# A third chunk of gate and up moved to the seven-product scheme; adapter masks in ScalarE's copies, second adapter rows by GpSimd's transfers

## The chip, the cores and the metric

One core of a Trainium2 chip. The metric is the device time in microseconds of one execution of the program; the profile is of one execution, in microseconds from its first instruction (ns where marked).

## The reference, cut to what matters

x has 8 samples of 128 tokens and 512 features, float32. The change touches the first half of the first layer, a gated feed-forward with low-rank adapters chosen for each sample:

```python
def lora_add(base, inp, A, B):
    Ab, Bb = A[layer_idx][lora_indices], B[layer_idx][lora_indices]
    t = einsum('bri,bni->bnr', Ab, inp)
    return base + einsum('bor,bnr->bno', Bb, t) * SCALE
gate = lora_add(x @ W_gate.T, x, A_gate, B_gate)      # F = 1376, rank 16
up   = lora_add(x @ W_up.T,   x, A_up,   B_up)
act  = silu(gate) * up
down = lora_add(act @ W_down.T, act, A_down, B_down)
```

Behind it come an int8 layer with a residual, and a second layer of routed adapters; the change does not touch them.

## The kernel before, in words

**Precision.** Every float32 operand is split into a high part (a copy to fp32r by ScalarE, `high`) and a rest (the difference, by VectorE, `rest`, L793). A product is three matmuls: high·high, high·low, low·high (L1236 to L1238).

**Tiling.** Features lie in partitions. The 1024 tokens are two halves of 512 columns. F is cut into 11 chunks of 128 (the last padded). A *plain* chunk c (`plain_main`, c < PLAIN = 3) takes, for each half, gate and up over four slices of 128 features: 4 x 2 x 3 = 24 matmuls of 128x512. The other chunks treat (up, gate) x (two halves of the features) x (two halves of the tokens) as 2x2 blocks and use seven block products instead of eight, each of 2 x 3 = 6 matmuls (`block_product`): A11, S1, A12, S2, S3, A22, S4. They need sums of the weights (`sum_w`, three operations on VectorE, then `split_s`) and four sums of the inputs, T1 to T4 (`sum_t`, `split_t`, tiles TF, TXH, TXL), and copies between banks by ScalarE (`seed` X to Y, `take_u2`, `take_u3`) and additions by VectorE (`add_u4`, `up_1`). X, Y, Z are PSUM banks 0, 1, 2. `PLAIN_BANKS` gives the banks of the plain chunks; (0,1) has 0 and 1, (1,1) has 2 and 3.

**Adapters.** `t_gu` computes t for a half, high rows in partitions 0 to 63 of a bank, low rows in 64 to 127. `low_t` (ScalarE, L437) copies the low rows to TB, `mask_t` (VectorE, L832) adds the two and multiplies by the pair mask into TM. `rhs_gu` makes RGU, high part in one block of 32 rows, rest in another, and `copy_r` (ScalarE, L447) fills the other block with the high part again. The adapter weights BGU are split the same way by `split_b`; their second rows come for chunks 0 and 1 from a second ScalarE copy (semaphore b_twice), for later chunks from a transfer by GpSimd's queue (`copy_b`, L387). Adapter matmuls are `lora` (96 rows, 256 columns, L1256), eight for a chunk in either scheme.

**Order.** Each engine's order is written out by hand. TensorE: chunk 0 half 0, (1,0), t_gu of both halves, (0,1), (1,1), the adapters of those four, chunk 2 (both halves, then adapters), then `for c in range(PLAIN, FC)` (L1377) one chunk by seven products with the down products of earlier chunks between: three of them, items 0, 1, 2, at the first turn, one afterwards. A down item is `down_a` (2 matmuls) and `down_main` (12), and needs its weights and its act split (`split_wd`, `split_act0`). ScalarE and VectorE run lists of the same steps (from L530 and L900); each waits in place, so what stands behind a waiting step waits too. silu(c, h) writes the one tile sil of its half, so the next silu of that half waits for the product act(c, h) of VectorE that reads it (`act_done`). SP's queue loads weights in a fixed order, GpSimd's the second half of x and the transfers of `copy_b`.

## Time and profile before

| | us |
|---|---|
| runs shown (3), median | 300.17 (300.16 to 300.95) |
| the profiled execution | 300.37 |
| its span, first to last instruction | 298.6 |
| TensorE matmul busy | 293.6, 98%, 1376 matmuls |
| VectorE, ScalarE, GpSimd busy | 207.7, 154.5, 8.6 |
| granted TensorE clock, mean | 1.0 of full |

A busy time on TensorE is modelled: matmuls are pipelined, a row's length is longer than the distance to the next. So distances between starts are read, and idle times come from the waits. On the other engines a length is that of the instruction, and the next one may start a tenth before its end. The columns of a timeline are start, length, engine, line, operation, out<-in, shapes, count of merged instructions, and in brackets the idle time before and what ended it.

### The profile page before, as it was taken

The page shows a single profiled execution, that of the slowest core. Times are in us where ns is not written, and L with a number is a line of the kernel's source. Part 1 is how long each engine was busy: PE and PEld are TensorE (multiplying, and loading weights), DVE is VectorE, ACT ScalarE, POOL GpSimd, SP SyncE. Part 2 cuts the span into 40 slices and gives each one's busy share as a digit, 9 for nine tenths or more (in the row PEclk, how much of TensorE's full clock was granted, in tenths as well). Part 3 has the DMA queues.
Part 4 walks back from the last instruction along what each step waited for, and adds up shares of the span by engine and source line. Part 5 has one row for each costly group of instructions (what it writes and reads, how often), then busy time and mean ns, then how long its engine had stood idle before and what let it go on. Part 6 is the DMA issues. An engine that isn't in the chain of part 4 may idle for free.

```text
span 298.6 us, 4217 instructions
## 1 busy us (share of the span) xinstructions
PE 293.6 (98%) x1376; PEld 243.0 (81%) x1376; DVE 207.7 (70%) x408; ACT 154.5 (52%) x276; POOL 8.6 (3%) x21
## 2 busy tenths in 40 slices
PE   8999999999999999999999999999999999999995
PEld 6898887888888888888888878788889987788784
DVE  1589899736676675857546688767867959738764
ACT  4579958515455665455455664657514766122210
POOL 1400000000000000000000000000000000000000
PEclk9999999999999999999999999999999999999999
DMA  6826523421231303040111756410000000000016
GB/s 193 265 78 179 177 73 103 143 53 61 82 100 42 125 18 127 15 124 23 31 37 70 257 234 205 186 33 2 0 0 0 3 0 2 0 0 0 1 39 244
DMA packets 13511, 24.84 MB, mean 83 GB/s; under 512 B 2994, under 2 KB 6466, under 8 KB 13106
## 3 DMA queue, kind: packets, MB, share of 16 engines
q1 hardware_dynamic: 12658, 22.24, 22.5%
q0 software_dynamic: 832, 2.33, 3.1%
q8 instruction: 11, 0.18, 0.2%
q14 instruction: 10, 0.08, 0.1%
HBM read 21.29 MB, written 2.10 MB: 78 GB/s over the span
## 4 chain that ended last, share of the span: by engine, by line
PE 90%; DVE 5%; ACT 3%; issue 2%; POOL 0%; ACTq 0%; DVEq 0%; POOLq 0%
PE bank L1236 24%; PE bank L1237 23%; PE bank L1238 23%; PE bank L1480 4%; PE bank L1256 3%; PE bank L1481 2%; PE bank L1343 2%; PE bank L1309 2%; PE bank L1308 2%; DVE act L868 1%; PE bank L1492 1%; PE bank L1251 1%; PE bank L1250 1%; PE bank L1331 1%; PE bank L1350 1%
## 5 line engine op out<-in xcount | busy, mean ns | idle before, releaser
L1236 PE MATMUL bank<-PH,WSH 128*128 128x512 f32 x88 | 34.6, 394 | 0.3 <-ACT bank L399 0.2
L1237 PE MATMUL bank<-PL,WSH 128*128 128x512 f32 x88 | 34.5, 392 | 0.0
L1238 PE MATMUL bank<-PH,WSL 128*128 128x512 f32 x88 | 34.3, 389 | 0.0
L1236 PE MATMUL bank<-TXH,WSH 128*128 128x512 f32 x64 | 25.0, 391 | 0.0
L1237 PE MATMUL bank<-TXL,WSH 128*128 128x512 f32 x64 | 25.0, 391 | 0.0
L1238 PE MATMUL bank<-TXH,WSL 128*128 128x512 f32 x64 | 24.9, 389 | 0.0
L1236 PEld LDWEIGHTS bank<-PH,WSH 128*128 128x128 f32 x88 | 16.6, 188 | 3.7 <-ACT bank L399 0.6
L1238 PEld LDWEIGHTS bank<-PH,WSL 128*128 128x128 f32 x88 | 16.5, 188 | 3.6
L399 ACT ACTIVATE A0H<-act 128x512 fp32r<-128x512 f32 x11 | 6.9, 630 | 23.5 <-DVE act L877 22.0
L462 ACT ACTIVATE sil<-bank 128x512 f32<-128x512 f32 x22 | 12.8, 594 | 11.9 <-PE bank L1256 11.7
L1237 PEld LDWEIGHTS bank<-PL,WSH 128*128 128x128 f32 x88 | 16.6, 189 | 2.8
L399 ACT ACTIVATE PH<-XF 128x512 fp32r<-128x512 f32 x16 | 9.3, 624 | 16.6 <-PE bank L1238 11.8
L1237 PE MATMUL bank<-A0L,WDH 128*128 128x512 f32 x44 | 17.2, 391 | 0.0
L1238 PE MATMUL bank<-A0H,WDL 128*128 128x512 f32 x44 | 17.2, 390 | 0.0
L793 DVE TENSOR_TENSOR WSL<-w_sum,WSH 128x1024 fp32r<-128x1024 f32 (+2 forms) x10 | 11.2, 1118 | 8.6 <-ACT WSH L399 8.5
L1236 PE MATMUL bank<-A0H,WDH 128*128 128x512 f32 x44 | 17.1, 390 | 0.0
L399 ACT ACTIVATE snap<-bank 128x512 f32<-128x512 f32 x16 | 9.6, 598 | 13.3 <-PE bank L1238 13.3
L1256 PEld LDWEIGHTS bank<-RGU,BGU 96*128 96x128 f32 x88 | 14.1, 190 | 2.1
L793 DVE TENSOR_TENSOR BGU<-b_raw,BGU 32x1024 fp32r<-32x1024 f32 x11 | 13.4, 1215 | 2.0 <-ACT BGU L399 1.9
L1256 PE MATMUL bank<-RGU,BGU 96*128 96x256 f32 x88 | 14.8, 283 | 0.0
L873 DVE TENSOR_TENSOR bank<-bank,snap 128x512 f32<-128x512 f32 x8 | 5.6, 699 | 12.7 <-ACT snap L399 12.7
L1238 PEld LDWEIGHTS bank<-TXH,WSL 128*128 128x128 f32 x64 | 12.0, 188 | 2.6
(238 smaller groups left out, 755.7 us busy)
## 6 DMA issues: line engine op xcount, KB each, us to landing
wd_raw<-in_w_dn SPq DMA_DIRECT2D x20, 256.0 KB, 2.9
w_raw<-in_w_gu SPq DMA_DIRECT2D x9, 512.0 KB, 3.4
out_t<-XF SPq DMA_DIRECT2D x8, 256.0 KB, 2.2
v_raw<-in_l_v SPq DMA_DIRECT2D x1, 1792.0 KB, 8.2
s_raw<-in_l_s SPq DMA_DIRECT2D x1, 1536.0 KB, 6.2
b_raw<-in_b_gu SPq DMA_DIRECT2D x88, 16.0 KB, 1.7
BGU<-BGU POOLq DMA_DIRECT2D x9, 128.0 KB, 2.2
XF<-in_x SPq DMA_DIRECT2D x4, 256.0 KB, 5.1
```

The lines of the kernel that those rows point to most:

```text
L399: return nc.scalar.activation(dst, src, ACT.Copy)
L462: nc.scalar.activation(sil[h][:, :], gate[:, :], ACT.Silu).then_inc(sil_done[h], 1)
L793: return nc.vector.tensor_tensor(dst, src, f32(hi), ALU.subtract)
L1236: nc.tensor.matmul(bank, wh, mh, start=start, stop=False, skip_group_check=True)
L1237: nc.tensor.matmul(bank, wh, ml, start=False, stop=False, skip_group_check=True)
L1238: return nc.tensor.matmul(bank, wl, mh, start=False, stop=stop, skip_group_check=True)
L1256: last = nc.tensor.matmul(bank[:, p * QT:(p + 1) * QT], BGU[c % 2][:, 2 * h + p, g * P:(g + 1) * P], RGU[:, h, 2 * g + p, :], start=False, ...
L1308: nc.tensor.matmul(bank[:, :], ADN[n % 4][:, :, :].rearrange("p a m -> p (a m)"), hi[:, :], start=(f == 0), stop=(f == FC - 1), skip_group ...
L1309: nc.tensor.matmul(bank[0:64, :], ADN[n % 4][:, 0, :], lo[:, :], start=False, stop=(f == FC - 1), skip_group_check=True).then_inc(tdn_done, 1)
L1343: nc.tensor.matmul(PB[3][:, :], idle[:, 0:P], idle[:, :], start=True, stop=True)
L1480: nc.tensor.matmul(one[:, 0:CUT], w, v[:, 0:CUT], start=first, stop=final, skip_group_check=True)
L1481: last = nc.tensor.matmul(two[:, 0:ZN - CUT], w, v[:, CUT:ZN], start=first, stop=final, skip_group_check=True)
```

## The change

PLAIN goes from 3 to 2, so chunk 2 is made by seven products; its three sums of weights, their split, and the products' copies and additions come with it, and the first turn of the loop carries two down items instead of three. TensorE now makes the adapters of half 1 first, then of half 0. The mask is applied by `low_t` (two copies with the mask as scale, one for each sample of a pair) and by `mask_t` (two scalar_tensor_tensor: high rows times mask plus TB), in place of an addition and a multiplication. The second rows of BGU for chunks 0 and 1 and all of RGU's are now transfers by GpSimd's queue (`copy_b(0)`, `copy_r(0)`, `copy_b(1)`, `copy_r(1)`, six in all), and the ScalarE copies are gone. The lists of ScalarE and VectorE are put in a new order around it.

```diff
--- before.py
+++ after.py
@@ -57,13 +57,13 @@
...
-PLAIN = 3
+PLAIN = 2
 A11, A12, A22, S3, S1, S2, S4 = range(7)
...
-PLAIN_BANKS = {(0, 0): (4, 5), (1, 0): (6, 7), (0, 1): (0, 1), (1, 1): (2, 3), (2, 0): (4, 5), (2, 1): (6, 7)}
+PLAIN_BANKS = {(0, 0): (4, 5), (1, 0): (6, 7), (0, 1): (0, 1), (1, 1): (2, 3)}
 ITEMS = HALVES * FC
...
@@ -224,8 +224,8 @@
         warm_zero, idle_zero = sems("warm_zero", "idle_zero")
...
         w0_hi, w0_lo, w_hi, w_lo, s_part, s_sum, s_hi, s_lo = sems("w0_hi", "w0_lo", "w_hi", "w_lo", "s_part", "s_sum", "s_hi", "s_lo")
-        t_done, t_low, t_sum, t_masked, r_hi, r_lo = sems("t_done", "t_low", "t_sum", "t_masked", "r_hi", "r_lo")
-        b_copy, r_copy, w_free, b_twice = [sem("b_copy0"), sem("b_copy1")], sem("r_copy"), sem("w_free"), sem("b_twice")
+        t_done, t_low, t_masked, r_hi, r_lo = sems("t_done", "t_low", "t_masked", "r_hi", "r_lo")
+        b_copy, r_copy, w_free = [sem("b_copy0"), sem("b_copy1")], [sem("r_copy0"), sem("r_copy1")], sem("w_free")
         tx_sum, tx_hi, tx_lo = sems("tx_sum", "tx_hi", "tx_lo")
...
         p1_done, seeded, u2_done, s2_done, u3_done, s3_done, u4_done, up0_done, z_done, u1_done = sems(
@@ -262,6 +262,10 @@
         def a_tile(b, which):
...
+
+        def of_sample(ap, b):
+            return ap.rearrange("p (u b n) -> p u b n", u=2, b=2)[:, :, b, :]
+
         def a_of(b):
...
@@ -304,7 +308,6 @@
             def load_b(c):
...
                     sp.wait_ge(b_lo, c - 1)
-                    sp.wait_ge(b_twice, min(c - 1, 2))
                 for b in range(B):
...
                     sp.dma_start(b_raw[row:row + RANK, b // 2, :], b_gu[bass.DynSlice(who[b], 1), c].rearrange("a r n -> r (a n)")).then_inc(b_in[c % 2], 16)
@@ -345,7 +348,6 @@
             load_w(4)
...
             sp.wait_ge(r_lo, 4)
-            sp.wait_ge(r_copy, 2)
             for h in range(HALVES):
...
                     sp.dma_start(bd_raw[RANK * j:RANK * j + RANK, h, :],
@@ -389,6 +391,16 @@
                 r, other = b_first(c), 2 * PAIR - b_first(c)
...
+            def copy_r(h):
+                pool.wait_ge(r_hi, 2 * h + 2)
+                for g in range(2):
+                    r, other = g * PAIR, PAIR - g * PAIR
+                    pool.dma_start(RGU[other:other + PAIR, h, 2 * g:2 * g + 2], RGU[r:r + PAIR, h, 2 * g:2 * g + 2]).then_inc(r_copy[h], 16)
+
+            copy_b(0)
+            copy_r(0)
+            copy_b(1)
+            copy_r(1)
             for c in range(2, FC):
...
@@ -428,27 +440,23 @@
                 act.wait_ge(b_in[c % 2], 16 * B * (c // 2 + 1))
...
                     act.wait_ge(gate_done[1], c - 1)
+                if c in (2, 3):
+                    act.wait_ge(gate_done[0], c - 1)
                 r = b_first(c)
                 high(BGU[c % 2][r:r + PAIR], b_raw[r:r + PAIR]).then_inc(b_hi, 1)
-                if c < 2:
-                    other = 2 * PAIR - r
-                    high(BGU[c % 2][other:other + PAIR], b_raw[r:r + PAIR]).then_inc(b_twice, 1)
...
                 act.wait_ge(t_done, h + 1)
-                high(TB[h][:, :], TGU[h][2 * PAIR:4 * PAIR, :]).then_inc(t_low, 1)
+                act.wait_ge(cst_in, 16)
+                for b in range(2):
+                    last = nc.scalar.activation(of_sample(TB[h][:, :], b), of_sample(TGU[h][2 * PAIR:4 * PAIR, :], b), ACT.Copy, scale=pair_mask[2 * PAIR:4 * PAIR, b:b + 1])
+                last.then_inc(t_low, 1)
...
                     high(RGU[r, h, 2 * g:2 * g + 2], TM[h][r, :]).then_inc(r_hi, 1)
-
-            def copy_r(h):
-                for g in range(2):
-                    r, other = g * PAIR, PAIR - g * PAIR
-                    last = high(RGU[other:other + PAIR, h, 2 * g:2 * g + 2], TM[h][r:r + PAIR, :])
-                last.then_inc(r_copy, 1)
...
                 act.wait_ge(tx_sum, t + 1)
@@ -510,7 +518,6 @@
...
                 act.wait_ge(r_lo, 4)
-                act.wait_ge(r_copy, 2)
                 act.wait_ge(bd_in, 16 * 2 * HALVES)
...
@@ -542,36 +549,36 @@
             rhs_gu(0)
...
             split_b(1)
+            split_t(T1)
             rhs_gu(1)
             split_w(2)
-            copy_r(0)
-            copy_r(1)
-            split_t(T1)
+            split_s(2)
+            split_t(T2)
+            silu(0, 1)
+            silu(1, 1)
+            split_b(2)
+            seed(2)
+            split_t(T3)
             silu(0, 0)
-            silu(0, 1)
-            split_b(2)
             silu(1, 0)
-            silu(1, 1)
-            split_t(T2)
+            split_act0(0)
+            split_wd(0)
+            silu(2, 0)
+            split_act0(1)
+            split_wd(1)
+            take_u2(2)
+            split_t(T4)
             split_w(3)
+            take_u3(2)
             split_s(3)
             split_b(3)
-            split_t(T3)
-            split_act0(0)
-            split_wd(0)
-            split_act0(1)
-            split_wd(1)
-            split_t(T4)
-            silu(2, 0)
-
-            for c in range(PLAIN, FC):
+
+            for c in range(PLAIN + 1, FC):
                 more = c + 1 < FC
-                if c > PLAIN:
-                    split_act0(c - 1)
+                split_act0(c - 1)
                 silu(c - 1, 1)
                 seed(c)
-                if c > PLAIN:
-                    split_wd(c - 1)
+                split_wd(c - 1)
                 if more:
...
                 else:
@@ -584,9 +591,6 @@
                     split_wd(FC - 1)
...
                 take_u3(c)
-                if c == PLAIN:
-                    split_act0(2)
-                    split_wd(2)
                 if more:
...
                 else:
@@ -814,6 +818,8 @@
                 i = c - PLAIN
...
                 dve.wait_ge(s_lo, c)
+                if not i:
+                    dve.wait_ge(w_lo, PLAIN)
                 nc.vector.tensor_tensor(w_sum[:, 0:2, :], w_raw[:, 0:1, :].to_broadcast([P, 2, QT]), w_raw[:, 1:4:2, :], ALU.subtract).then_inc(s_part, 1)
...
                 nc.vector.tensor_tensor(w_sum[:, 2, :], w_raw[:, 1, :], w_sum[:, 1, :], ALU.subtract).then_inc(s_part, 1)
@@ -831,11 +837,10 @@
...
                 dve.wait_ge(t_low, h + 1)
-                nc.vector.tensor_tensor(TB[h][:, :], TGU[h][0:2 * PAIR, :], TB[h][:, :], ALU.add).then_inc(t_sum, 1)
-                dve.wait_ge(t_sum, h + 1)
-                nc.vector.tensor_tensor(TM[h][:, :].rearrange("p (u b n) -> p u b n", u=2, b=2), TB[h][:, :].rearrange("p (u b n) -> p u b n", u=2, b=2),
-                                        pair_mask[0:2 * PAIR].rearrange("p (u b) -> p u b", u=2).unsqueeze(3).to_broadcast([2 * PAIR, 2, 2, P]),
-                                        ALU.mult).then_inc(t_masked, 1)
+                for b in range(2):
+                    last = nc.vector.scalar_tensor_tensor(of_sample(TM[h][:, :], b), of_sample(TGU[h][0:2 * PAIR, :], b), pair_mask[0:2 * PAIR, b:b + 1],
+                                                          of_sample(TB[h][:, :], b), ALU.mult, ALU.add)
+                last.then_inc(t_masked, 1)
...
                 dve.wait_ge(t_masked, h + 1)
@@ -927,40 +932,40 @@
             mask_t(1)
...
             rhs_gu(1)
+            sum_t(T2)
+            sum_w(2)
+            sum_t(T3)
             split_w(2)
-            sum_t(T2)
-            sum_t(T3)
+            split_t(T1)
+            split_s(2)
+            act_plain(0, 1)
+            act_plain(1, 1)
+            split_b(2)
+            split_t(T2)
             act_plain(0, 0)
-            act_plain(0, 1)
-            split_t(T1)
-            split_b(2)
             act_plain(1, 0)
-            act_plain(1, 1)
+            split_act0(0)
+            split_wd(0)
+            split_t(T3)
             sum_t(T4)
+            split_act0(1)
+            split_wd(1)
+            add_u4(2)
+            split_t(T4)
             sum_w(3)
             split_w(3)
-            split_t(T2)
+            act_0(2)
+            up_1(2)
             split_s(3)
             split_b(3)
-            split_t(T3)
-            split_act0(0)
-            split_wd(0)
-            split_t(T4)
-            split_act0(1)
-            split_wd(1)
-            act_plain(2, 0)
-
-            for c in range(PLAIN, FC):
+
+            for c in range(PLAIN + 1, FC):
                 more = c + 1 < FC
-                if c > PLAIN:
-                    split_act0(c - 1)
-                    act_1(c - 1)
-                else:
-                    act_plain(2, 1)
+                split_act0(c - 1)
+                act_1(c - 1)
                 if more:
                     sum_w(c + 1)
-                if c > PLAIN:
-                    split_wd(c - 1)
+                split_wd(c - 1)
                 if more:
...
                 else:
@@ -971,9 +976,6 @@
                 else:
...
                     split_wd(FC)
-                if c == PLAIN:
-                    split_act0(2)
-                    split_wd(2)
                 if more:
...
                 else:
@@ -1268,12 +1270,9 @@
...
                 pe.wait_ge(b_lo, c + 1)
-                if c < 2:
-                    pe.wait_ge(b_twice, c + 1)
-                else:
-                    pe.wait_ge(b_copy[c % 2], 16 * (c // 2))
+                pe.wait_ge(b_copy[c % 2], 16)
                 pe.wait_ge(r_lo, 2 * h + 2)
-                pe.wait_ge(r_copy, h + 1)
+                pe.wait_ge(r_copy[h], 32)
                 gate, up = (PB[n] for n in PLAIN_BANKS[c, h])
...
                 lora(gate, c, h, 0).then_inc(gate_done[h], 1)
@@ -1359,20 +1358,12 @@
             t_gu(0)
...
             plain_main(0, 1)
-            pe.wait_ge(t_sum, 2)
+            pe.wait_ge(t_masked, 2)
             plain_main(1, 1)
+            plain_lora(0, 1)
+            plain_lora(1, 1)
             plain_lora(0, 0)
-            plain_lora(0, 1)
             plain_lora(1, 0)
-            plain_lora(1, 1)
-            pe.wait_ge(s_lo, 3)
-            pe.wait_ge(w_lo, 3)
-            pe.wait_ge(act_done[0], 1)
-            plain_main(2, 0)
-            pe.wait_ge(act_done[0], 2)
-            plain_main(2, 1)
-            plain_lora(2, 0)
-            plain_lora(2, 1)
...
                 i = c - PLAIN
@@ -1393,7 +1384,7 @@
                 pe.wait_ge(seeded, i + 1)
...
                 pe.wait_ge(b_lo, c + 1)
-                pe.wait_ge(b_copy[c % 2], 16 * (c // 2))
+                pe.wait_ge(b_copy[c % 2], 16 * (c // 2 + 1))
                 lora(Y, c, 0, 0).then_inc(gate_done[0], 1)
...
                     pe.wait_ge(tx_lo, T2 + 1)
@@ -1401,15 +1392,13 @@
                 n = items[0]
...
                 down_a(n)
-                if not i:
-                    pe.wait_ge(act_done[0], 3)
                 down_o(n, 0)
...
                 if not i:
-                    pe.wait_ge(act_done[1], 3)
+                    pe.wait_ge(act_done[0], 2)
                 down_main(n, range(1, KD)).then_inc(dn_done, 1)
```

## Rows read from the trace of the kernel before

**Rows 1.** Page, part 1: busy us, share of the span, instructions.
```profile
PE 293.6 (98%) x1376; PEld 243.0 (81%) x1376; DVE 207.7 (70%) x408; ACT 154.5 (52%) x276; POOL 8.6 (3%) x21
```

**Rows 2.** Waits of TensorE, whole run: us in total, times, longest.
```profile
PE bank L1236 <- ACT bank L399: 0.2, 1, 0.2
```

**Rows 3.** Timeline of TensorE: start us, length us, line, tiles, count.
```profile
27.34 0.39 PE L1236 MATMUL bank<-PH,WSH 128*128 128x512 f32 x1
...
32.78 2.08 PE L1256 MATMUL bank<-RGU,BGU 96*128 96x256 f32 x16
34.93 0.47 PE L1236 MATMUL bank<-PH,WSH 128*128 128x512 f32 x1
...
45.89 1.12 PE L1256 MATMUL bank<-RGU,BGU 96*128 96x256 f32 x8
46.85 0.40 PE L1236 MATMUL bank<-PH,WSH 128*128 128x512 f32 x1
...
49.37 0.39 PE L1238 MATMUL bank<-TXH,WSL 128*128 128x512 f32 x1
49.95 0.50 PE L1236 MATMUL bank<-PH,WSH 128*128 128x512 f32 x1 [0.20 <-ACT bank L399]
```

**Rows 4.** Timeline of ScalarE, same columns.
```profile
20.19 0.60 ACT L399 ACTIVATE TB<-bank 64x512 f32<-64x512 f32 x1 [2.14 <-PE bank L1251]
...
33.47 1.08 ACT L462 ACTIVATE sil<-bank 128x512 f32<-128x512 f32 x2 [0.38 <-PE bank L1256]
34.44 1.04 ACT L399 ACTIVATE BGU<-b_raw 32x1024 fp32r<-32x1024 f32 x1
```

**Rows 5.** ScalarE's forms by duration: count, busy us, mean ns, idle before.
```profile
L399 ACT ACTIVATE MSF<-bank 128x256 f32<-128x256 f32 x8 | 3.1, 387 | 5.2 <-PE bank L1481 5.2
```

**Rows 6.** VectorE's forms by duration, same columns.
```profile
L1037 DVE SCALAR_TENSOR_TENSOR XF<-bank,cst,XF 128x512 f32<-128x512 f32 x8 | 6.0, 748 | 5.6 <-PE bank L1238 5.6
```

**Rows 7.** Timeline of VectorE, columns as for TensorE.
```profile
20.89 0.68 DVE L834 TENSOR_TENSOR TB<-bank,TB 64x512 f32<-64x512 f32 x1 [0.80 <-ACT TB L399]
...
22.32 1.22 DVE L793 TENSOR_TENSOR BGU<-b_raw,BGU 32x1024 fp32r<-32x1024 f32 x1
23.57 1.40 DVE L793 TENSOR_TENSOR RGU<-TM,RGU 32x512 fp32r<-32x512 f32 x2
...
29.11 1.30 DVE L793 TENSOR_TENSOR WSL<-w_raw,WSH 128x256 fp32r<-128x256 f32 x2
30.32 1.22 DVE L858 TENSOR_TENSOR TF<-XF,TF 128x1024 f32<-128x1024 f32 x1
31.45 1.22 DVE L858 TENSOR_TENSOR TF<-XF 128x1024 f32<-128x1024 f32 x1
34.09 1.29 DVE L868 TENSOR_TENSOR act<-sil,bank 128x512 f32<-128x512 f32 x2 [1.42 <-ACT sil L462]
...
40.13 0.69 DVE L817 TENSOR_TENSOR w_sum<-w_raw 128x512 f32<-128x512 f32 x1
...
41.66 0.95 DVE L793 TENSOR_TENSOR WSL<-w_raw,WSH 128x768 fp32r<-128x768 f32 x1
42.52 1.22 DVE L793 TENSOR_TENSOR TXL<-TF,TXH 128x1024 fp32r<-128x1024 f32 x1
43.66 1.22 DVE L793 TENSOR_TENSOR WSL<-w_sum,WSH 128x1024 fp32r<-128x1024 f32 x1
...
47.30 0.68 DVE L793 TENSOR_TENSOR A0L<-act,A0H 128x512 fp32r<-128x512 f32 x1
...
48.03 0.69 DVE L793 TENSOR_TENSOR WDL<-wd_raw,WDH 128x512 fp32r<-128x512 f32 x1
```

**Rows 8.** Timeline of GpSimd: issue of one transfer.
```profile
35.77 0.52 POOL L390 DMA_DIRECT2D BGU<-BGU  x1 [23.20 <-ACT BGU L399]
```

**Rows 9.** Tile BGU, 15 to 70 us: its transfers, issue to landing.
```profile
DMA to landing us min/median/max: 2.2/3.5/4.1
```

**Rows 10.** Tile w_raw, 20 to 60 us: its loads, issue to landing.
```profile
DMA to landing us min/median/max: 3.3/3.5/5.7
```

## The prediction

> **What bounds the kernel now.** I began with the busy shares: TensorE is busy 98% of the span [rows 1]. A busy share of modelled matmuls can hide gaps, so the list of who TensorE waited for came next. Once it has begun, it is shown waiting once in the whole run, 0.2 us, for a ScalarE copy [rows 2]. So every matmul taken away should come off the end, and every new wait of TensorE lands on it in full. Then I read TensorE's timeline for its pace. The 24 matmuls of one plain half start at 27.34 and the adapters' behind them at 32.78 [rows 3]: 5.44 / 24 = 0.227 us each, whatever the modelled length of 0.39. Eight adapter matmuls take 46.85 − 45.89 = 0.96, 0.12 each, so the sixteen from 32.78 would be over at 34.70; chunk 2 begins at 34.93, 0.23 late. At chunk 3 the matmul after the one at 49.37 was due at 49.60 and came at 49.95, 0.35 late [rows 3]. The first matmul after each gap is also 0.1 us long for its kind (0.47, 0.50). Today's waits around the change thus come to 0.23 + 0.35 + 2 × 0.1 = 0.8 us.
>
> Last I read the other two engines between 18 and 50 us, since they feed all this. VectorE has one gap there, 1.42 us ahead of its first product at 34.09 [rows 7], and runs without one from there past 48 us. It is the engine to count.
>
> **Removed from TensorE.** A plain chunk is 2 halves × 24 main matmuls = 48; a chunk by seven products is 7 × 2 × 3 = 42. Adapter matmuls stay at eight. Six fewer at 0.227 is **−1.36 us**. Nothing else is taken from TensorE, and up to 32.78 its order is as it was; its wait ahead of 27.34, now for the mask of half 1, is met by 25.7 as counted below. What the seven products need is another matter: today chunk 2 needs only its own halves of weights, ready before 31 us, and act(0,0). Now its first product takes bank 0, so needs act(0,1), and then sums of weights, T1, T2, the adapter transfer and, some 7 us in, the split of the first down weights. All of that used to have until 46.85 or later.
>
> **ScalarE.** Gone: two second adapter copies (about 1.05 each, as the one at 34.44 [rows 4]) and four of 32x512 in copy_r. These were behind nobody's wait at their old places, but ScalarE sat ahead of VectorE's steps. New: the adapter mask in low_t, two copies of 64x256 from PSUM in place of one of 0.60 [rows 4]. The trace has no copy with a scale from memory; bounds are 0.387, a plain one of 256 columns [rows 5], and 0.60, the one of 512. I take 0.49 halfway, as the operand should not be free. With 0.1 overlap between two (the two silus from 33.47 run 1.08, to 34.55, and the copy behind them starts at 34.44 [rows 4]) a pair takes 0.88: t_low comes at 21.07. Of an ACTIVATE the Trainium skill (ScalarE: Activation LUTs, section What ACT_TABLE_LOAD costs) says that each pointer operand adds about 93 ns; by that it would be 0.387 + 0.093 = 0.48 and the sum the same within 0.02; by the bare row, 0.2 less.
>
> **VectorE, first deadline.** Today a mask costs two operations, from 20.89 to 22.32 = 1.43 [rows 7]. Now: two SCALAR_TENSOR_TENSORs of 64x256. At 512 columns this form takes 0.748 [rows 6] against 0.68 for a TENSOR_TENSOR, so for half the columns 0.748 − 0.26 = 0.49 (1024 columns take 1.22 and 512 take 0.69, so 256 are worth 0.26). A pair takes 0.9. From t_low, step by step, each up to the start of the next: mask 21.1 to 22.0; split_b(0) waits for ScalarE's copy (20.19 + 0.8 + 1.05 = 22.1) and takes 1.25 (22.32 to 23.57); two RGU rests 1.43; mask 0.9; split_b(1) 1.25; RGU rests 1.43. That is 22.1 + 6.26 = **28.35**, against 29.11 today [rows 7]. (The weights that sum_w(2) reads were there for split_w(2) at 29.11 today.) From there, where today stand split_w(2), two sums and a gap, the new order has six things ahead of act(0,1): sum_t(T2) 1.13 (30.32 to 31.45), sum_w(2) 1.53 (40.13 to 41.66), sum_t(T3) 1.13, split_w(2) 0.86 (41.66 to 42.52), split_t(T1) 1.14 (42.52 to 43.66) and split_s(2), of equal size, 1.14 [rows 7]: 6.93. So act(0,1) starts at 35.3, ends at 36.0, and TensorE follows 0.15 behind it, as today (34.09 + 0.68 to 34.93): **36.1** instead of 34.70, a wait of **1.4**. silu(0,1) is no help or hindrance; it is done about 34.1.
>
> **Second deadline.** There is one sil tile for each half, so silu(1,1) waits for act(0,1) and split_b(2) stands behind it on ScalarE: silu 36.05, split_b(2) 36.55 to 37.6. VectorE meanwhile: act(1,1) at 36.7, split_b(2) 37.65 to 38.9, split_t(T2) to 40.05, act(0,0) to 40.75, then again a silu of 0.6 that had to wait, act(1,0) 41.4 to 42.0, split_act0(0) 0.60, adapter and WDL, which from 47.30 end at 48.72 [rows 7]: 1.42. wd_lo(0) is done at **43.4**. TensorE, started at 36.1, would reach down_a(0) after three products, two adapter matmuls and a product: 36.1 + 0.1 + 4 × 1.36 + 0.24 = 41.9. That is a second wait of **1.5**, wherever it shows. The third, small: take_u2 stands on ScalarE behind split_act0(1), split_wd(1) and silu(2,0), and gives S3 up to 0.2; I take 0.15, bounds 0 and 0.3. Behind that, two whole down items are TensorE's cover (24 down matmuls and 4 adapter ones, 6.4 us), and split_t(T4), sum_w(3) and split_w(3) are done by 51.2, 3.7 us before chunk 3. From there the loop is the steady one.
>
> **The transfers.** GpSimd's queue had nothing before 35.77; it now issues six transfers at 0.52 each [rows 8] as their copies end, the last by 28.8, so nothing of it delays copy_b(2). They land in 2.2 to 4.1 us [rows 9]: RGU of half 1 by about 32.8, and gate(0,1) is needed only by 34.7. The one that counts is copy_b(2), issued at 37.65: its landing at 39.9 to 41.8 meets a TensorE that wants it at 40.3, but down_a(0) waits to 43.4 anyway, and 41.8 + 0.24 + 1.36 = 43.4. It costs nothing on its own up to 4.1, and beyond that all of it. The Trainium skill (DMA: Bandwidth & Descriptors, section Anatomy of one DMA — SWDGE (gpsimd) path) fits such a transfer at about 2.0 us + bytes / 436 GB/s, some 2.3 us for these 128 KB, twice the ScalarE copy that it replaces; by it copy_b(2) would land at 39.95 and the sum would not move, and the rows hold that only for the best. SP's queue loses two waits. Its load_w(3) now waits for VectorE's w_lo(3), due at 28.35 + 1.13 + 1.53 + 1.13 + 0.95 = 33.1, and loads stand behind it; what they bring is first wanted by split_b(3) and sum_w(3), past 48 us, far more than the 5.7 of the longest such load [rows 10].
>
> **Sum.** New waits 1.4 + 1.5 + 0.15, restarts 3 × 0.1, less 0.8 of today, less 1.36: **+1.2 us**. Span 298.6 to 299.8; the profiled execution, 300.37, to 301.6. It lies 0.2 over the median of the runs shown, 300.17, so against that **301.4**. Bounds of the parts: the masks at their cheapest (0.39, and 0.42, the 0.69 of 512 columns less 0.26) take 0.4 off, restarts at nothing 0.3, VectorE's second chain without its two waits for silus 1.0; the masks at their dearest (0.60 and 0.75, the forms of 512) add 0.7. A difference under 0.3% (0.9 us) is not told from none here.
>
> **Rivals.**
> 1. *Only the first wait stays.* If the silu of (1,1) and (1,0) do not hold VectorE, the second wait falls to about 0.5 and the whole to +0.2 (300.4). For it: ScalarE is otherwise light there. Against: the single sil tile is in the code, and 0.6 + wake-up twice is what the row at 33.47 shows. Chance 0.20, from −0.9 to +0.8.
> 2. *Covered: faster.* Place: VectorE ahead of act(0,1). If that product is done by 34.6, 1.4 us sooner than I count, TensorE finds bank 0 free; wd_lo(0) then comes at 42.0 and down_a(0), due at 40.4, still waits 1.6, unless the chain between is short too. The point from which it decides: both waits together 0.8 give 0.8 + 0.15 + 0.2 − 0.8 − 1.36 = −1.0 (299.2); with both gone it is −1.9 (298.3). For it: the gap of 1.42 in today's row [rows 7] and some 4.5 us less of copies on ScalarE. Against: six measured durations in series. Chance 0.07.
> 3. *A late transfer.* Landings stretch under load: a w_raw load took up to 5.7 [rows 10], and load_w(3) and 16 small loads run just then. copy_b(2) at 5.7 lands at 43.4, TensorE's down_a(0) goes to 45.0 and the total to +2.8: 303.0. Chance 0.09, from +2.0 up.
> The forecast has 0.64, from +0.8 to +2.0.
>
> **Numbers.** Slower by over 0.3% is the forecast's and the third's, less what lies under +0.9: 0.70; within, 0.23; faster 0.07. The range leaves out rival 2, a third of rival 1 and half of rival 3, 0.07 + 0.07 + 0.05: 300.2 to 302.5.
>
> **What would show it.** Right: an idle of about 1.4 on TensorE at 34.7 put down to VectorE's act product, a second of 1 to 1.7 before down_a(0) or split between it and Y's adapter matmul at 40; VectorE without a gap from 22 to 36; 6 fewer matmuls of 128x512. Wrong: TensorE starts chunk 2 by 35 (rival 2), or copy_b(2) landing above 4.1 with everything behind it late (rival 3), or a new wait before chunk 3, where I count on 3.7 us of cover.

## The result, and the profile after

The changed kernel takes 302.70 us (median of 7, 301.58 to 304.29), the kernel before on the same chip 300.27: ratio 1.0081 [1.0064, 1.0098], so slower by 2.4 us. I had forecast 301.4, range 300.2 to 302.5. The sign and the two places of the loss came as forecast; the size did not, and the median lies 0.2 above the range. Three executions of quite another length (591.34 of e2_b1_late, 416.85 of e10_head_two_sil, 365.74 of the kernel before) are left out of all medians and ranges below.

The profiled execution is the longest of the seven, 304.29 with a span of 302.5. Page, part 1, against [rows 1]; 1370 matmuls are six fewer, as counted:

```profile
PE 294.1 (97%) x1370; PEld 242.8 (80%) x1370; DVE 210.3 (70%) x413; ACT 152.8 (51%) x275; POOL 11.5 (4%) x27
```

What TensorE waited for (total us, times, longest), against [rows 2]. The row for GpSimd is the start of the program.

```profile
PE bank L1238 <- DVE act L873: 2.7, 1, 2.7
PE bank L1342 <- POOL idle L381: 1.3, 1, 1.3
PE bank L1307 <- DVE WDL L797: 1.0, 1, 1.0
```

TensorE's timeline around the two waits, against [rows 3]:

```profile
33.00 2.14 PE L1258 MATMUL bank<-RGU,BGU 96*128 96x256 f32 x16
37.87 0.72 PE L1238 MATMUL bank<-PH,WSH 128*128 128x512 f32 x1 [2.74 <-DVE act L873]
38.39 0.63 PE L1239 MATMUL bank<-PL,WSH 128*128 128x512 f32 x1
...
40.95 0.57 PE L1239 MATMUL bank<-TXL,WSH 128*128 128x512 f32 x1
41.37 0.39 PE L1240 MATMUL bank<-TXH,WSL 128*128 128x512 f32 x1
...
43.63 0.40 PE L1258 MATMUL bank<-RGU,BGU 96*128 96x256 f32 x2
...
45.03 0.39 PE L1240 MATMUL bank<-TXH,WSL 128*128 128x512 f32 x1
46.38 0.51 PE L1307 MATMUL bank<-A0H,ADN 128*128 128x512 f32 x1 [0.96 <-DVE WDL L797]
...
47.66 0.50 PE L1238 MATMUL bank<-TXH,WSH 128*128 128x512 f32 x1
```

The sixteen adapter matmuls were over at 33.00 + 1.92 = 34.92, and chunk 2 starts at 37.87: a first wait of 2.95 where I had 1.4. The second runs from 45.26 to 46.38, 1.12 where I had 1.5. S3 (47.66) waits for nothing. Between the waits stands something that I had not priced at all: from 38.39 to 40.95 six matmuls take 2.56, 0.43 each, and from 41.37 to 43.63 ten take 2.26, 0.23 each. Busy time by stretch, with the granted clock in the column behind POOL's, says why:

```profile
35.00:38.00 3.00, 0.26 (x3) 0.16 (x2) 2.73 (x3) 0.70 (x2) 0.00 (x0) 0.99 0.88 259
38.00:41.40 3.40, 3.40 (x9) 2.64 (x10) 2.67 (x3) 1.93 (x4) 0.49 (x1) 0.51 0.50 142
41.40:46.00 4.60, 4.02 (x19) 3.03 (x17) 2.84 (x6) 3.79 (x9) 0.00 (x0) 1.00 0.13 30
```

After the idle stretch TensorE's clock was at its lower level, 1.2 of 2.4 GHz, up to about 41.4. The Trainium skill (TensorE: Matmul & The Clock Gate, Part 1, "Wait — 56ns, not 53.3ns?") has the same two paces for 512 columns, 427 ns cold and 216 ns warm; the rows agree with the first and show 0.23 for the second.

The terms of this execution, by due times: 2.95 + 1.12 of waits, 1.49 for the slow pace (worked out beside e11_after_again below), 0.3 of restarts, less 0.8 of before's waits and 1.36 of matmuls, make +3.7; the adapter matmuls began 0.22 later than in before (33.00 and 32.78). Together 3.9, as the spans have it (302.5 and 298.6).

The chain behind the first wait, on VectorE, against [rows 7]:

```profile
27.01 1.22 DVE L797 TENSOR_TENSOR BGU<-b_raw,BGU 32x1024 fp32r<-32x1024 f32 x1 [1.21 <-ACT BGU L411]
28.68 1.40 DVE L797 TENSOR_TENSOR RGU<-TM,RGU 32x512 fp32r<-32x512 f32 x2 [0.46 <-ACT RGU L411]
30.11 1.23 DVE L863 TENSOR_TENSOR TF<-XF,TF 128x1024 f32<-128x1024 f32 x1
...
37.05 0.68 DVE L873 TENSOR_TENSOR act<-sil,bank 128x512 f32<-128x512 f32 x1
38.45 0.69 DVE L873 TENSOR_TENSOR act<-sil,bank 128x512 f32<-128x512 f32 x1 [0.72 <-ACT sil L470]
39.39 1.22 DVE L797 TENSOR_TENSOR BGU<-b_raw,BGU 32x1024 fp32r<-32x1024 f32 x1 [0.24 <-ACT BGU L411]
...
42.89 0.69 DVE L873 TENSOR_TENSOR act<-sil,bank 128x512 f32<-128x512 f32 x1 [1.03 <-ACT sil L470]
44.30 0.69 DVE L873 TENSOR_TENSOR act<-sil,bank 128x512 f32<-128x512 f32 x1 [0.72 <-ACT sil L470]
```

From sum T2 to act(0,1) it takes 37.05 − 30.11 = 6.94, for 6.93 counted. But it starts at 30.11 and not at 28.35, behind two gaps that are put down to ScalarE's copies. ScalarE, and the loads that it waited for (SyncE's issues of the adapter weights):

```profile
23.46 0.83 ACT L452 ACTIVATE TB<-bank,cst 64x256 f32<-64x256 f32 x2
25.92 1.06 ACT L411 ACTIVATE BGU<-b_raw 32x1024 fp32r<-32x1024 f32 x1 [1.62 <-DMA b_raw<-in_b_gu]
27.00 1.06 ACT L411 ACTIVATE TXH<-TF 128x1024 fp32r<-128x1024 f32 x1
27.96 1.27 ACT L411 ACTIVATE RGU<-TM 32x512 fp32r<-32x512 f32 x2
...
40.82 0.58 ACT L411 ACTIVATE bank<-bank 128x512 f32<-128x512 f32 x1 [1.47 <-PE bank L1240]
```

```profile
6.83 8.09 SPq L306 DMA_DIRECT2D a_raw<-in_a_gu  x8
15.09 9.44 SPq L313 DMA_DIRECT2D b_raw<-in_b_gu  x16
```

The last small load of chunk 1's adapter weights is issued at 24.53 and its data are used at 25.92; ScalarE was free at 24.3. In the profile of before it looked like this, the loads by SyncE and then ScalarE's copy of them:

```profile
13.88 9.29 SPq L310 DMA_DIRECT2D b_raw<-in_b_gu  x16
```

```profile
24.77 2.14 ACT L399 ACTIVATE BGU<-b_raw 32x1024 fp32r<-32x1024 f32 x2
```

The issues were over by 13.88 + 9.29 = 23.17, and ScalarE, held by its second copy of chunk 0's rows, came to these data only at 24.77 and waited for nothing. The change took that cover away, and in this execution the issues also started 1.2 later.

### The profile page after: what moved, and what is told of

The parts are those of the page before. It is cut to its first block, busy times and chain, and to the rows that moved or that the text cites. A ratio compares the mean times of both kernels' runs of the same rounds, so it can differ in the third digit from the quotient of the medians.

```text
span 302.5 us, 4211 instructions
## 1 busy us (share of the span) xinstructions
PE 294.1 (97%) x1370; PEld 242.8 (80%) x1370; DVE 210.3 (70%) x413; ACT 152.8 (51%) x275; POOL 11.5 (4%) x27
## 4 chain that ended last, share of the span: by engine, by line
PE 82%; DVE 6%; SPq 5%; issue 3%; ACT 2%; DMA 2%; DVEq 0%; ACTq 0%
PE bank L1238 23%; PE bank L1239 22%; PE bank L1240 22%; PE bank L1469 4%; PE bank L1258 3%; PE bank L1470 2%; SPq L313 2%; PE bank L1307 2%; PE bank L1308 2%; DMA ids_sb<-in_ids 1%; SPq L305 1%; SPq L306 1%; DVE TF L863 1%; DVE WSL L797 1%; DVE act L873 1%
## 5 line engine op out<-in xcount | busy, mean ns | idle before, releaser
L1238 PE MATMUL bank<-PH,WSH 128*128 128x512 f32 x78 | 31.1, 399 | 2.7 <-DVE act L873 2.7
L1239 PE MATMUL bank<-PL,WSH 128*128 128x512 f32 x78 | 31.0, 398 | 0.0
L1240 PE MATMUL bank<-PH,WSL 128*128 128x512 f32 x78 | 30.8, 395 | 0.0
L1238 PE MATMUL bank<-TXH,WSH 128*128 128x512 f32 x72 | 28.5, 396 | 0.0
L1239 PE MATMUL bank<-TXL,WSH 128*128 128x512 f32 x72 | 28.3, 393 | 0.0
L1240 PE MATMUL bank<-TXH,WSL 128*128 128x512 f32 x72 | 28.0, 389 | 0.0
L1238 PEld LDWEIGHTS bank<-PH,WSH 128*128 128x128 f32 x78 | 14.9, 191 | 5.4 <-issue 2.9
L1238 PEld LDWEIGHTS bank<-TXH,WSH 128*128 128x128 f32 x72 | 13.7, 190 | 3.0 <-ACT snap L411 0.3
L1240 PEld LDWEIGHTS bank<-TXH,WSL 128*128 128x128 f32 x72 | 13.7, 190 | 3.0
L1239 PEld LDWEIGHTS bank<-TXL,WSH 128*128 128x128 f32 x72 | 13.7, 190 | 2.5
```

The source lines that it names most:

```text
L1238: nc.tensor.matmul(bank, wh, mh, start=start, stop=False, skip_group_check=True)
L1239: nc.tensor.matmul(bank, wh, ml, start=False, stop=False, skip_group_check=True)
L1240: return nc.tensor.matmul(bank, wl, mh, start=False, stop=stop, skip_group_check=True)
```

## Experiments

Eleven runs, in four groups. Ratios are to the kernel before on the same chip.

### The parts without the seventh chunk, and holds in the kernel before

**e3_parts_only**: the kernel before with the masks and the transfers of the change (the diff is put in words; split_b of a later chunk also waits for half 0's adapters).

```diff
 PLAIN = 3
+  low_t, mask_t with the mask; copy_b(0), copy_r(0), copy_b(1), copy_r(1) on GpSimd
-  b_twice copies, copy_r on ScalarE
```

> The kernel before (PLAIN = 3) with only the masks in ScalarE's copies and the second adapter rows by GpSimd's transfers. Theory: these two parts are off TensorE's path there; 300.0 to 300.6, no difference from before. Rival (the transfers are late and cost by themselves): the adapters of (0,0) at 32.8 wait for a landing, 0.3 to 1 us slower, 300.6 to 301.3.

300.28 (12 executions), ratio 1.0000 [0.9992, 1.0009]. Masks and transfers cost nothing by themselves in before's order; the loss is in chunk 2 and its order.

**e4_hold_short** and **e8_hold_long**: the kernel before, in which TensorE waits ahead of chunk 2 for a VectorE step that it does not need.

```diff
             pe.wait_ge(act_done[0], 1)
+            pe.wait_ge(tx_lo, 1)      # e4;  e8: pe.wait_ge(b_lo, 3)
             plain_main(2, 0)
```

> The kernel before with TensorE held at chunk 2 until VectorE has split T1 (36.5): an idle of about 1.7 us and nothing else. It measures what an idle costs by itself. Theory: the idle, less the 0.35 that it takes from the wait at chunk 3, about +1.4: 301.6 to 301.9 if this idle is too short for the clock to fall, about 1 more in those executions where it falls. Rival (an idle of TensorE is regained later): under +0.7.

302.22 (301.04 to 303.92), ratio 1.0074 [1.0048, 1.0100]. The profiled execution, 301.04, shows the idle and a clock that held:

```profile
36.35 0.47 PE L1236 MATMUL bank<-PH,WSH 128*128 128x512 f32 x1 [1.80 <-DVE TXL L793]
36.66 0.39 PE L1237 MATMUL bank<-PL,WSH 128*128 128x512 f32 x1
```

Four executions with a mean granted clock of 0.998 or more took 301.04 to 302.22; three at 0.992 to 0.994 took 303.04 to 303.92. Nothing else was altered, so one hold already has two prices, 301.4 and 303.2 by the medians of the two groups, 1.8 apart where I had expected about 1. Only the first of the seven has a profile, so how long the idle was in the others is not known. The rival, an idle that is regained, falls.

> The kernel before with TensorE held at chunk 2 until VectorE has split the adapter rows of chunk 2 (37.8): an idle of about 3 us and nothing else. Theory: the clock falls in every execution or nearly (the short hold, 1.8 us, had it in 3 of 7), so +2.6 for the idle and +1.2 to 1.8 for matmuls 0.43 apart: 304.0 to 305.0, all mean clocks at 0.995 or under. Rival (the fall is by chance and does not depend on the idle's length): again under half of the executions, median 303.

305.44 (304.05 to 305.66), ratio 1.0155 [1.0136, 1.0175], the clock at 0.987 to 0.994 in all five; that is 0.4 above what I had expected, and the rival falls. The idle of 3.75 is followed by nine matmuls about 0.43 apart:

```profile
38.65 0.77 PE L1236 MATMUL bank<-PH,WSH 128*128 128x512 f32 x1 [3.75 <-DVE BGU L793]
39.22 0.63 PE L1237 MATMUL bank<-PL,WSH 128*128 128x512 f32 x1
...
42.63 0.57 PE L1236 MATMUL bank<-PH,WSH 128*128 128x512 f32 x1
43.04 0.39 PE L1237 MATMUL bank<-PL,WSH 128*128 128x512 f32 x1
```

### The clock in the changed kernel

**e1_fill**: ten matmuls of zeros that add nothing to their bank stand in the idle time.

```diff
             plain_lora(0, 0)
+            for i in range(10):
+                nc.tensor.matmul(PB[7][:, :], idle[:, 0:P], idle[:, :], start=False, stop=False, skip_group_check=True)
             plain_lora(1, 0)
```

> The changed kernel with ten matmuls of zeros (about 2.1 us) that TensorE adds into a bank of (1,0) ahead of the last adapters, where it otherwise idles. Theory: the loss beyond my sum is the halved clock that follows the idle time at 35 us; with the idle filled the granted clock is 1.000 in every execution, the matmuls of A11 and S1 are 0.227 us apart again, and the time is 301.4 to 302.2 with less spread than the changed kernel's 301.6 to 304.3. Rival (the clock falls by chance, or for another reason than the idle): the mean clock is below 1 in about half of the executions as before, and the time is 302.7 or more, since the ten matmuls are added.

302.24 (302.09 to 302.68, 6), ratio 1.0065 [1.0052, 1.0077], and a clock of 0.998 to 1.000 in every one, so the rival (half of them below 1, 302.7 or more) falls. The filler takes away the long executions, not the delay: act(0,1) starts at 36.36 in the profile, the first product at 37.18, 2.3 after the adapters would have ended without it (32.94 + 1.92), and the second wait is 1.38. So the median gains only 0.1 to 0.5 on the changed kernel's two.

**e11_after_again**: the changed kernel, unaltered, beside the two runs of the next group.

> The changed kernel once more, unaltered, on the chip of the two runs beside it. My theory (the idle of 1.9 to 2.7 us ahead of the first product lets TensorE's clock fall in some executions and not in others): executions with a mean granted clock of 0.998 or more take 301.4 to 302.3, those at 0.99 take 302.7 to 304.3, and both kinds appear; the median lies between 301.8 and 303.2. Rival (the missing 1.3 us is VectorE's chain alone, and the clock only follows): executions at a full clock come out at 302.5 or more as well.

302.34 (301.73 to 303.32, 6), ratio 1.0069 [1.0051, 1.0087]. At a clock of 1.0: 301.73, 302.02, 302.13, 302.55; at 0.992 and 0.993: 303.32, 303.01. The rival's "302.5 or more at a full clock as well" fails in three of four, and the upper end of mine is missed once, by 0.25. The median is inside the prediction's range. Its profiled execution (302.02, span 300.2) is the forecast, nearly row for row. VectorE's chain, then TensorE:

```profile
29.02 1.23 DVE L863 TENSOR_TENSOR TF<-XF,TF 128x1024 f32<-128x1024 f32 x1
...
35.96 0.68 DVE L873 TENSOR_TENSOR act<-sil,bank 128x512 f32<-128x512 f32 x1
...
40.69 0.68 DVE L873 TENSOR_TENSOR act<-sil,bank 128x512 f32<-128x512 f32 x1
```

```profile
33.41 2.08 PE L1258 MATMUL bank<-RGU,BGU 96*128 96x256 f32 x16
36.78 0.47 PE L1238 MATMUL bank<-PH,WSH 128*128 128x512 f32 x1 [1.29 <-DVE act L873]
...
41.05 0.40 PE L1258 MATMUL bank<-RGU,BGU 96*128 96x256 f32 x2
...
42.44 0.40 PE L1240 MATMUL bank<-TXH,WSL 128*128 128x512 f32 x1
44.17 0.51 PE L1307 MATMUL bank<-A0H,ADN 128*128 128x512 f32 x1 [1.34 <-DVE WDL L797]
```

Due at 33.41 + 1.92 = 35.33, started at 36.78: a wait of 1.45. Due at 42.44 + 0.23 = 42.67, started at 44.17: 1.50. SyncE's first adapter load was issued at 5.29 here, and ScalarE found chunk 1's data there. The same eighteen matmuls from the first product to Y's adapters take 41.05 − 36.78 = 4.27 here and 43.63 − 37.87 = 5.76 in the profile above: the lower clock costs 1.49 there. Not all of it reaches the end. From the first product to down_a(0) it is 44.17 − 36.78 = 7.39 here and 46.38 − 37.87 = 8.51 above, 1.12 more, since the second wait is 1.12 in place of 1.50. That wait did not shrink by the whole 1.49 because the slow product also held the helpers: seed(2), ScalarE's copy between banks, waited 1.47 for it (40.82), and act(0,0) behind it came 5.84 after act(0,1) instead of 4.73.

### Where in the chain

**e2_b1_late**: split_b(1) behind rhs_gu(1) on both engines, and GpSimd's copy_r(1) ahead of copy_b(1) likewise (the diff shows ScalarE's list without its other lines).

```diff
-            split_b(1)
             rhs_gu(1)
+            split_b(1)
```

> The changed kernel with split_b(1) put behind rhs_gu(1) on ScalarE and VectorE (and the transfer of RGU ahead of BGU's on GpSimd). Theory: VectorE's chain was lengthened by 1.2 to 1.7 us because the second set of b_raw loads lands at 25.9 in a slow execution; behind rhs_gu(1) nobody waits for it, the idle on TensorE at 35 us is about 2.0 in place of 2.74, and the median falls by 0.3 to 1.0, to 301.7 to 302.4. Rival (the chain's own work is what counts): the wait and the time stay as they were, 302.7.

303.18 (median of five, 302.42 to 303.65), ratio 1.0094 [1.0076, 1.0113]: no gain. VectorE now waited 0.77 for RGU, since ScalarE's copy of T1 stood ahead of it, and 0.27 for BGU. The first wait was left at 2.27 in the profiled execution, where the clock held at 1.00; in the other four it was 0.993 or 0.994. One wait was exchanged for another, so the run does not show what the late load is worth.

```profile
37.30 0.47 PE L1238 MATMUL bank<-PH,WSH 128*128 128x512 f32 x1 [2.27 <-DVE act L873]
```

**e6_two_sil**: the silus of chunk 1 get tiles of their own, so that they do not wait for VectorE's products (the waits and readers that go with it are left out of the diff).

```diff
-                nc.scalar.activation(sil[h][:, :], gate[:, :], ACT.Silu)
+                nc.scalar.activation((snap2, snap3)[h][:, :] if c == 1 else sil[h][:, :], gate[:, :], ACT.Silu)
```

> The changed kernel with silu(1,0) and silu(1,1) written to snap2 and snap3, idle till then, so that they need not wait for the act products of chunk 0. It takes away the cause that I named for the second wait and leaves the first. Theory: the idle ahead of the first down matmul, 0.96 to 1.4 and what is hidden behind it, gets 0.8 to 1.0 shorter, the first stays at 2.3; time 0.7 to 1.0 under the changed kernel at the same clock, 300.8 to 301.2 at clock 1.000 and 302 to 303 where the clock falls. Rival (the second wait comes from the transfer of BGU for chunk 2 or from VectorE's plain amount of work): less than 0.3 changes.

302.70 (301.01 to 303.85), ratio 1.0063 [1.0038, 1.0089]; at a clock of 1.0 301.01 and 301.65, at 0.994 the other four. The second wait is 0.65 in its profile, against 0.96 in the changed kernel's, both at the lower clock. At a full clock the kernel is about 0.7 quicker than the changed one, by two executions; the four at the lower clock (302.53 to 303.85) gain nothing on its 303.35, the median of the changed kernel's six. There the helpers wait for the slow first product instead. The first wait stayed, and behind it the clock fell in the profile:

```profile
37.48 0.77 PE L1244 MATMUL bank<-PH,WSH 128*128 128x512 f32 x1 [2.22 <-DVE act L879]
38.05 0.63 PE L1245 MATMUL bank<-PL,WSH 128*128 128x512 f32 x1
```

**e9_head**: two steps moved, both ahead of act(0,1).

```diff
 VectorE
             sum_t(T1)
+            sum_t(T2)
             mask_t(0)
...
             rhs_gu(1)
-            sum_t(T2)
 ScalarE
-            split_t(T1)
             rhs_gu(1)
+            split_t(T1)
```

> The changed kernel with two steps moved, both ahead of act(0,1): VectorE's sum T2 now stands before the first mask, where VectorE waits for ScalarE's masked copy (0.66 to 0.92 us idle), and ScalarE's copy of T1 stands behind RGU of half 1 instead of ahead of it. My theory (VectorE's chain to act(0,1) sets the first wait, and its start was late because ScalarE's copies for BGU and RGU of half 1 were): the chain loses the 1.14 of the sum and 0.4 of the wait for RGU, act(0,1) starts at 34.6 to 35.1 instead of 36.4 or later, TensorE idles 0.2 to 0.7 there, the granted clock stays at 1.0, and the second wait stays near 1.4. Time 300.0 to 300.7, all executions within 0.5 us of each other, against 302.7 for the changed kernel. Rival (the amount of VectorE's work between the masks and the first down item is what costs, wherever it stands): the first wait shrinks and the second grows by as much; the time stays at 301.4 or more.

301.05 (300.77 to 301.89, 11), ratio 1.0020 [1.0011, 1.0030], against 1.0069 for the changed kernel beside it, and a clock of 0.998 or more in all eleven. 0.35 above my range: the first mask came at 22.29 behind T2, act(0,1) at 35.23, not by 35.1, and TensorE waited 1.05 in the profile, not 0.2 to 0.7. Part of this is one execution's late start, as T1 stood at 19.90; in e10_head_two_sil, with the same two moves, it stood at 19.02, act(0,1) came at 34.59 and the wait was 0.55. The second wait was 1.5 as before, so it did not grow by what the first lost, and the rival falls.

**e10_head_two_sil**: both edits together.

> The same two moves, and silu of chunk 1 written to two tiles of its own, so that silu(1,1) and silu(1,0) no longer wait for VectorE's products. My theory: the first wait is as in the run beside it, 0.2 to 0.7, and the second falls by the 0.7 to 1.4 that VectorE spent waiting for those silus; 299.0 to 299.8, so 0.5 to 1.2 less than the run beside it, and below the kernel before. Rival (the second wait is set by the adapter transfer or by VectorE's amount of work): within 0.3 of the run beside it.

300.27 (median of eleven, 299.72 to 301.03), ratio 0.9999 [0.9987, 1.0011]: 0.8 less than beside it, inside my 0.5 to 1.2, but 0.5 above the 299.0 to 299.8 that I gave, and not below the kernel before. Both runs are at a full clock throughout, so this measures the single sil tile more cleanly than e6, though the new wait below takes part of the gain. The wait before down_a(0) is gone, and another stands in its place, for the transfer of the second adapter rows; the second fence is its time from issue to landing.

```profile
40.76 0.48 PE L1264 MATMUL bank<-RGU,BGU 96*128 96x256 f32 x2 [1.00 <-DMA BGU<-BGU]
```

```profile
DMA to landing us min/median/max: 4.8/4.8/4.8
```

This is the prediction's third rival, in a kernel where nothing covers it any more: 4.8 where my bound was 4.1 [rows 9]. The profiles together show when it stretches. Issued after SyncE's weight load (load_w(3)) had landed, the transfer of chunk 2's rows took 2.2 (the changed kernel, e11, e9); issued while that load was under way, 2.7 (e6), 3.4 (e7), 4.2 (e5) and 4.8 (e10). In the changed kernel the two waits themselves put the transfer behind the load.

### Only the order

**e5_order**: the changed kernel with nothing but the lists of ScalarE and VectorE in another order. VectorE makes T1, T2 and T3 ahead of the masks, both masks together, sum_w(2) ahead of split_b(1), and split_t(T2) and split_wd(0) between the products. **e7_order_sil**: a like order, and the silus of e6. The diff shows part of VectorE's list in e5_order.

```diff
             sum_t(T1)
+            sum_t(T2)
+            sum_t(T3)
             mask_t(0)
+            mask_t(1)
             split_b(0)
             rhs_gu(0)
-            mask_t(1)
-            split_b(1)
             rhs_gu(1)
...
             act_plain(0, 1)
+            split_t(T2)
             act_plain(1, 1)
             split_b(2)
             act_plain(0, 0)
+            split_wd(0)
```

> The changed kernel with nothing changed but the order of the steps in ScalarE's and VectorE's lists up to chunk 3, so that act(0,1) no longer stands behind six steps and the first down weights no longer behind two silus. Theory: the loss lies in the order, not in the amount of work; TensorE waits 0.2 at chunk 2 and 0.65 ahead of S1 and nowhere else, the clock stays at 1.000, and the time is 1.0 to 1.4 under the kernel before: 298.9 to 299.5. Rival (VectorE has too much to do before 50 us whatever the order, or the transfers of RGU and BGU bind): waits of 2 us and more remain somewhere between 35 and 47, 300.3 or more.

> Both: an order of its own with the silus on two tiles. Theory: the only wait left at chunk 2 is 0.2 to 0.4; 0.1 to 0.3 under the run with the order alone. Rival: no difference from it.

e5_order: 299.72 (299.26 to 300.47, 12), ratio 0.9978 [0.9966, 0.9989], 0.2 above the upper end of what I had expected. e7_order_sil: 299.59 (299.00 to 299.97, 8), ratio 0.9971 [0.9960, 0.9983], not told from e5_order, so its rival stands; TensorE waited 0.96 ahead of chunk 2 in its profile, not 0.2 to 0.4. Both are faster than either kernel, and the clock is at 0.998 or more in all twenty executions. What is left of TensorE's waits around chunk 2 in e5_order:

```profile
35.22 0.47 PE L1238 MATMUL bank<-PH,WSH 128*128 128x512 f32 x1 [0.56 <-DVE act L873]
...
36.95 0.47 PE L1238 MATMUL bank<-TXH,WSH 128*128 128x512 f32 x1
...
40.00 0.48 PE L1258 MATMUL bank<-RGU,BGU 96*128 96x256 f32 x2
```

By their due times (the adapters began at 32.58, so 34.50; 36.68; 39.79) these are 0.72, 0.27 and 0.21, where I had expected 0.2 and 0.65. The third is the transfer again: issued at 35.65, it landed 4.2 later, at 39.85. With 0.3 for three restarts, less 0.8 of before's waits and 1.36 of matmuls, the sum is −0.66; measured −0.70. That is the gain of six matmuls, as large as counted, once the order no longer takes it back.

## Why the prediction was right and wrong

**Right at a full clock: the account.** e11's profile gives 1.45 + 1.50 + 0.3 − 0.8 − 1.36 = +1.1, against +1.2 of the forecast. Beside it, all of it came later, the adapter matmuls at 33.41 and not 32.78; with these 0.63 it is 1.7 for the 1.6 between the spans (300.2 and 298.6).

**Right: both places and what sets them.** The order of VectorE ahead of act(0,1), 6.94 for 6.93; the one sil tile of a half: its 0.72 twice in the rows of VectorE, and e10_head_two_sil takes 0.8 off e9_head. The pairs of masks measure 0.83 and 0.87 for 0.88 and 0.9. The copy with a scale from memory takes 466 ns. The Trainium skill (ScalarE: Activation LUTs, What ACT_TABLE_LOAD costs) has 93 ns for a pointer operand, which on the plain copy's 387 ns makes an estimate of 480; the trace agrees. The adapter transfer cost nothing in the changed kernel, as said, and makes TensorE wait when its cover goes (e10). Chunk 3 has no new wait.

**Wrong, the step that failed: "New waits 1.4 + 1.5 + 0.15, restarts 3 × 0.1".** A restart was priced at 0.1, the length of the first matmul, and nothing for the pace of those behind it. After the first idle TensorE's clock was at its lower level in four of seven executions of the first set (0.989 to 0.994) and two of six in e11. The slow pace adds 1.49 up to Y's adapters and 1.12 up to down_a(0) by the two profiles. Over all thirteen the seven at a full clock have a median of 302.02, inside my range, the six others 303.35; some of that 1.3 may be a longer idle in the slow ones. My bounds of the parts took in nothing for it; I had treated a wait of 1.4 as a piece of time and not asked at what pace TensorE goes on behind it. The holds in the kernel before show it without any of the change, and with the filler all six executions kept the clock. That the median fell outside the range, and not just inside it as in e11 (302.34), hangs on how many of the executions lost the clock.

**Wrong, a smaller step: the chain's start at 28.35.** It was summed on the assumption that VectorE alone counts ("VectorE without a gap from 22 to 36"). In e11 that holds: 29.02, with the masked copy done at 21.65 and not 21.07. In the profiled execution the start was at 30.11, in e1 at 29.42. Two causes there: chunk 1's adapter weights, which landed after ScalarE was free; and ScalarE's copy of T1, which I had let stand ahead of RGU as if it cost nothing, 0.46 in both rows. Where ScalarE waited for it, it came 19.1 after SyncE's first adapter load (6.83 to 25.92; in e1 6.23 to 25.22, 19.0; in e6 5.96 to 25.53, 19.6); where that load was issued at 5.29 (e11) there was no wait. In before the last issue was over at 23.17, so by the 1.39 of the changed kernel's profile (24.53 to 25.92) the data were there at 24.6 for a copy at 24.77: a cover of 0.2 that I had not read. It is an estimate: in e6 the data came 1.73 after the last issue, at 23.80. What makes up the 0.6 by which executions at a full clock exceed 301.4 stays open. e1's profile has the two gaps (0.47 and 0.46); e11's, an execution of 302.02, has neither, and there everything began 0.63 later. No run moves the load.

**Third wait of 0.15:** not there (45.45 for 45.44 due in e11).

Of the rivals, *only the first wait stays* was not the case, nor *covered* (e9, e10 and e5 show what it would have taken), nor *a late transfer*. Why e10's executions spread over 299.7 to 301.0 when the clock is full in all stays open; the transfer's landing may be the cause, but the one profile, of an execution of 300.16, cannot tell.

## What to carry to other kernels

Price a new wait of the engine that bounds the kernel twice: its length, and what the engine does after it. With about two microseconds of idle TensorE here could lose another 1.1 to 1.8 (the two profiles, and the two groups of e4_hold_short), in some executions only, so the range must hold both cases.

When a chain of steps on one engine decides, ask of each of its inputs on the other engines how late it may be; the copies that a change deletes may be what hid a load, and a step that is moved earlier may meet a transfer that it used to miss. And when a change takes work from the bounding engine and still loses, try the order of the helpers before giving it up: the same operations in another order turned +0.8% into −0.2%.

## What the runs showed of the hardware that was not expected

Whether the clock falls is not fixed by the length of the idle stretch. It held after a row of 2.27 (e2's profile) and fell after one of 2.22 (e6's) and 2.74; under the hold whose profile shows 1.80 (e4) the executions went both ways; under the one that shows 3.75 (e8) the mean was 0.994 or less in all five. Where it fell, six to nine matmuls of 512 columns ran 0.43 apart before the pace came back. A transfer of 128 KB by GpSimd's queue, 2.2 at best, took 2.7 to 4.8 from issue to landing when SyncE's load of weights was still under way at its issue, and 2.2 when that load had landed.
